# State-space stage: a bound on GpSimd's lead over VectorE, and block factors by tensor-scalar operations

**Profile.** The page is one execution under the profiler, slowest core; times in us unless marked ns, Lnnn a source line. Parts: engine busy times, 40 slices in busy tenths (PEclk is TensorE's granted clock), DMA queues, the critical chain, the costliest instruction groups (busy, mean ns, idle before and its releaser), DMA issues. The chain is left out here.

```text
span 3743.4 us, 50627 instructions
## 1 busy us (share of the span) xinstructions
PE 3272.0 (87%) x16204; PEld 1892.7 (51%) x16204; DVE 2609.0 (70%) x3818; ACT 1655.2 (44%) x4071; POOL 1582.9 (42%) x977
## 2 busy tenths in 40 slices
PE   2788888889898987799999869999999689999998
PEld 1234344444444443466666536666666356666665
DVE  5599999999999999476777545555555255555553
ACT  1464545455454644365566423333333133333332
POOL 1556464556555554000000045444454165555552
PEclk9799999999998999899999979999999799999999
DMA  1466565656565665100110010000000200000000
GB/s 48 166 211 212 192 215 188 211 192 226 177 226 176 223 209 179 54 23 22 34 34 17 25 65 17 17 17 17 17 17 12 70 18 23 22 22 22 22 17 18
DMA packets 146680, 343.51 MB, mean 92 GB/s; under 512 B 14898, under 2 KB 78470, under 8 KB 146582
## 3 DMA queue, kind: packets, MB, share of 16 engines
q1 hardware_dynamic: 138134, 334.02, 26.6%
q10 hardware_dynamic: 8448, 8.39, 0.7%
HBM read 320.87 MB, written 21.50 MB: 91 GB/s over the span
## 5 line engine op out<-in xcount | busy, mean ns | idle before, releaser
L1049 PE MATMUL ps_y<-hb,ident 128*128 128x512 f32 x1024 | 548.9, 663 | 182.1 <-DVE hb L673 180.9
L662 DVE TENSOR_TENSOR_SCAN ps_dA<-ps_dA,hb 128x1024 f32<-128x1024 f32 x256 | 585.6, 2288 | 76.7 <-ACT ps_dA L823 76.7
L560 POOL TENSOR_TENSOR hb<-bcB,du 128x1024 f32<-128x1024 f32 x256 | 597.3, 2358 | 37.7 <-DMA bcB<-bc_scratch 31.2
L1049 PEld LDWEIGHTS ps_y<-hb,ident 128*128 128x128 f32 x1024 | 195.9, 204 | 437.1 <-DVE hb L673 254.2
L1834 POOL TENSOR_TENSOR c_pr<-c_pr,c_inv 128x512 f32<-128x512 f32 (+1 forms) x256 | 233.8, 935 | 384.3 <-DVE c_inv L1959 382.4
L1403 ACT ACTIVATE b_pr<-b_ps_s,b_negmax 128x256 f32<-128x256 f32 (+1 forms) x512 | 263.8, 527 | 166.2 <-DVE b_negmax L1317 164.8
L2317 PE MATMUL c_ps_s<-c_hT,c_w 128*128 128x512 f32 x704 | 322.1, 604 | 17.2 <-DVE c_hid L2025 15.4
L823 ACT ACTIVATE ps_dA<-delta,a_neg 128x511 f32<-128x511 f32 x512 | 329.8, 675 | 0.7
L2077 ACT ACTIVATE c_pr<-c_ps_s,c_negmax 128x256 f32<-128x256 f32 (+1 forms) x512 | 222.0, 449 | 222.0 <-DVE c_negmax L1941 149.5
L673 DVE TENSOR_TENSOR hb<-ps_dA,bcC 128x1024 f32<-128x1024 f32 x256 | 312.0, 1219 | 4.3
L1811 POOL TENSOR_TENSOR c_q_cos<-c_q_cos,c_q_sin 128x1024 f32<-128x1024 f32 x64 | 150.8, 2357 | 311.4 <-DVE c_q_sin L1920 311.4
(11 more groups left out here) (244 smaller groups left out, 6364.9 us busy)
## 6 DMA issues: line engine op xcount, KB each, us to landing
bcB<-bc_scratch SPq DMA_DIRECT2D x256, 512.0 KB, 4.8
bcC<-bc_scratch SPq DMA_DIRECT2D x256, 512.0 KB, 3.9
c_x<-stream_scratch SPq DMA_DIRECT2D x16, 512.0 KB, 5.0
c_xr<-stream_scratch SPq DMA_DIRECT2D x16, 512.0 KB, 4.5
xn<-in_x_dram SPq DMA_DIRECT2D x8, 512.0 KB, 5.1
xr<-in_x_dram SPq DMA_DIRECT2D x8, 512.0 KB, 5.9
x_scratch<-xr SPq DMA_DIRECT2D x8, 512.0 KB, 4.9
b_x<-x_scratch SPq DMA_DIRECT2D x8, 512.0 KB, 4.1
```

Of the source, the lines that this page charges most:

```text
L560: pool.tensor_tensor(hb[:, s % RING, :, :], bcB[:, s % ROWS, :, :], bc(du[:, c % 2, :].unsqueeze(1), [P, NG, T]), ALU.mult)\
L662: dve.tensor_tensor_scan(flat(h_all), flat(h_all), flat(tile), 0.0, ALU.mult, ALU.add)\
L1049: last = pe.matmul(ps_y[:, :], W["ident"][:, :], hb[:, r % RING, i, :], start=False, stop=(g == GROUPS - 1 and i == terms - 1))
```

**Starting point.**

- time, median of 3 runs (lowest to highest): 3743.01 us (3740.74 to 3743.61)
- the profiled execution: own time, span: 3745.46 us, 3743.4 us
- busy in the whole span: PE, DVE, ACT, POOL: 87%, 70%, 44%, 42%
- busy in 680 to 850 us: PE, DVE, ACT, POOL: 152.0, 159.5, 93.1, 92.2 of 170 us
- granted TensorE clock in 680 to 850 us: 0.93
- VectorE's waits in 170 to 1440 us: 31.1 us for ACT (ps_dA), 19.2 and 17.7 us for PE (ps_y, ps_p)
- L131 on 1024 columns, first batch, GpSimd without products: 1226 ns
- L131, L132, L133 on 704 columns, 170 to 1440 us: mean of 28: 1041, 662, 816 ns
- the same three at 797 us, GpSimd still: 0.87, 0.53, 0.53 us

**Task.**

```python
def step(h, inp):                       # state space, 16 states for each of 512 channels
    d_t, u_t, B_t, C_t = inp
    dA = jnp.exp(d_t[:, :, None] * A[None])
    h = dA * h + (d_t * u_t)[:, :, None] * B_t[:, None, :]
    y_t = jnp.einsum('bdn,bn->bd', h, C_t)
    return (h, y_t)
...
def fp4_quant_dequant(x):               # _MID, _GRID: the grid's midpoints and values
    xb = x.reshape(shape[:-1] + (shape[-1] // BLOCK, BLOCK))
    scale = jnp.max(jnp.abs(xb), axis=-1, keepdims=True) / 6.0
    scale = jnp.maximum(scale, jnp.float32(1e-12))
    xn = xb / scale
    idx = jnp.searchsorted(_MID, jnp.abs(xn))
    q = _GRID[idx] * jnp.sign(xn) * scale
    return q.reshape(shape)
...
h = jax.nn.silu(fp4_linear(x, w_gate)) * fp4_linear(x, w_up)
return fp4_linear(h, w_down)
```

**Modification.** GpSimd's product for unit s waits, besides, until VectorE has weighed unit s - 3 (for the first three units of a batch, the last ones of the batch before). And the block factors of the rounding come from tensor-scalar operations with immediate constants, three operations after the reduction instead of four; the tile of constants goes.

```diff
-FP4_PART_STEPS = 9
-def fp4_part(dve, st, rows, blk, work, cst, p, n, part):
+def fp4_part(dve, st, rows, blk, work, p, n, part):
...
     if part == 0:
-        sixth, least, under = (bc(cst[0:p, i:i + 1], [p, g]) for i in range(3))
         st.link(dve.tensor_reduce(amax, blocks, AX.X, ALU.max, apply_absolute_value=True))
-        st.link(dve.tensor_tensor(scale, amax, sixth, ALU.mult))
-        st.link(dve.tensor_tensor(scale, scale, least, ALU.max))
+        st.link(dve.tensor_scalar(scale, amax, 1.0 / 6.0, 1e-12, ALU.mult, ALU.max))
         st.link(dve.reciprocal(inv, scale))
-        return st.done(dve.tensor_tensor(inv, inv, under, ALU.mult))
+        return st.done(dve.tensor_scalar(inv, inv, 1.0 - 2.0 ** -24, None, ALU.mult))
...
-    RING, ROWS = 8, 4
+    RING, ROWS, LEAD = 8, 4, 3
...
                         pool.wait_ge(b_in[s % ROWS].s, b_in[s % ROWS].at(b, landed(s)))
+                        if s >= LEAD:
+                            pool.wait_ge(weighed.s, weighed.at(b, s - LEAD + 1))
+                        elif prev:
+                            pool.wait_ge(weighed.s, weighed.at(b - 1, SCANS + s - LEAD + 1))
                         if s >= RING:
                             pool.wait_ge(summed.s, summed.at(b, s - RING + 1))
```

More of the change, by code:

```diff
@@ L287, in mamba_and_fp4_ffn @@
         tick = sb("tick", [P, 1])
-        cst = sb("cst", [P, 3])
         xn = sb("xn", [P, TT, D])
@@ L330, in mamba_and_fp4_ffn @@
         xr_in = S("a_xr_in", 16)
-        x_steps = S("a_x_steps", TT + 1 + FP4_PART_STEPS)
-        h_steps = S("a_h_steps", TT * FP4_PART_STEPS)
+        x_steps = S("a_x_steps", TT + 1 + FP4_STEPS)
+        h_steps = S("a_h_steps", TT * FP4_STEPS)
         mv_ready = S("a_mv", TT)
@@ L497, in _ @@
             pool.memset(nought[:, :], 0.0).then_inc(s_zero, 1)
-            for i, value in enumerate((1.0 / 6.0, 1e-12, 1.0 - 2.0 ** -24)):
-                pool.memset(cst[:, i:i + 1], value).then_inc(s_zero, 1)
-            pool.wait_ge(s_zero, 9)
+            pool.wait_ge(s_zero, 6)
             def prepare(n, s):
@@ L585, in _ @@
             dve.wait_ge(s_w, 16 * 7)
-            dve.wait_ge(s_zero, 9)
+            dve.wait_ge(s_zero, 6)
             dve.wait_ge(s_aneg, 1)
@@ L612, in prepare @@
                         dve.wait_ge(xn_turned.s, xn_turned.at(n, DC))
-                    last = fp4_part(dve, xs, xn[:, :, :].rearrange("p t d -> p (t d)"), blk_x, work, cst, P, TT * D, part)
+                    last = fp4_part(dve, xs, xn[:, :, :].rearrange("p t d -> p (t d)"), blk_x, work, P, TT * D, part)
                     if part == 2:
@@ L642, in ffn @@
                             dve.wait_ge(h_ready.s, h_ready.at(b, t + 1))
-                        last = fp4_part(dve, hs, rows, blk, work, cst, P, I, s - HIDDEN[t])
+                        last = fp4_part(dve, hs, rows, blk, work, P, I, s - HIDDEN[t])
                         if s == HIDDEN[t] + 2:
@@ L681, in _ @@
             act.wait_ge(s_aneg, 2 + 5 * IC)
-            act.wait_ge(s_zero, 9)
+            act.wait_ge(s_zero, 6)
             def softplus(m, c):
@@ L846, in _ @@
             pe.wait_ge(s_w, 16 * 7)
-            pe.wait_ge(s_zero, 9)
+            pe.wait_ge(s_zero, 6)
             pe.wait_ge(s_aneg, 2 + 5 * IC)
```

**Estimate beforehand.** VectorE was taken to bound the state-space stage, losing 112 us to waits beside GpSimd in eight batches; three quarters of that, 84 us, was expected back, giving 3659 us, range 3622 to 3712 us.

**Outcome.** Run time went down by 2.6%.

| | before | after |
|---|---|---|
| time, median of 4 runs | 3742.8 us | 3644.25 us |
| ratio, 95% interval | | 0.9739 [0.9722, 0.9756] |
| span of the profiled execution | 3743.4 us | 3645.7 us |
| VectorE busy, whole span | 2609.0 us | 2516.7 us |
| VectorE's waits, 130 to 1500 us: for ScalarE (ps_dA), for TensorE (ps_y, ps_p) | 76.7, 23.5, 18.1 us | 91.6, 9.3, 15.8 us |

A forecast was written before the change was run, and what follows sets the result against it.

The forecast's parts named there:

- What bounds the stage: VectorE, with waits for the port in its busy time: State-space stage: VectorE sets the pace, 92 to 94% busy; small operations lose 112 us in eight batches beside GpSimd.
- the sum: Losses of L125, L126, L128 (73 us), L131 (13 us), parts 1 (about 16 us): 102 us in 7.3 batches, 112 in eight.
- One factor operation less takes one possible wait away: Block factors of the rounding: L125 and L126 become one operation, sparing one possible wait; no separate size given.
- The product lies under the scan: GpSimd's 2.3 us product, released by a weighing, runs beside a 2.29 us scan and should end before the block operations.
- bursts can't form: GpSimd's products in the state-space stage: with the new wait, bursts of three can't form; no separate size.
- a lead of two to three units has products ready in time: GpSimd's products for VectorE's scans: a lead of two to three units still has them ready; no size given.
- Three quarters of the loss come back, 84 us: VectorE's small operations in the state-space stage: three quarters of the 112 us lost, 84 us, were expected back.
- TensorE was expected to take some of it back: State-space stage: TensorE, next at 85 to 88% busy, is near enough to take back some gain; no separate size.
- GpSimd's step sizes, du and block scaling still fall where they fall: GpSimd's other work stays unplaced by the wait, a reason to expect only three quarters of the 112 us.
- The way to the other side: additions to delta come late, ScalarE frees xin late, the scans wait: Late exponentials hold up scans: 20 us a batch lost against 14 won, 3790 us; chance of slower 0.07.

**Why the kernel became faster, and where the prediction held.**

**The main cause.** VectorE's small operations of the 4-bit rounding stand still far less while GpSimd multiplies. In these traces some instructions of VectorE waited while a GpSimd instruction ran: multiplications and additions with both inputs in SBUF (0.20 us alone, 2.39 us beside a product), and the tensor-scalar ones (0.19 us alone, 2.38 us beside a product). The scan and the weighing, which take one of their inputs from PSUM, do not mind (means of 2287 to 2288 and 1218 to 1219 ns in every run). Before the change GpSimd ran ahead and caught up in bursts, at any place. The change releases each product by a weighing; VectorE goes on from there with a scan of 2.29 us, and the product, 2.35 us, is in most places over when the sensitive operations come. VectorE's busy time fell by 92.3 us, the time by 98.5 us. The new wait alone, with the four factor operations of the kernel before, saved 72.9 us; the new factor operations alone saved 41.6 us.

How much the rounding operations waited can be added up: for each form, what its instructions took above the shortest duration of that form (for example 0.20 us on 44 columns, 0.87 us for the block product on 704).

| kernel | time above the undisturbed durations | products that start right behind another, of 256 | run time |
|---|---|---|---|
| before | 124 us | 75 | 3742.8 us |
| new factor operations alone | 95 us | 80 | 3701.3 us |
| new wait alone | 49 us | 9 | 3670.05 us |
| the change | 43 us | 9 | 3644.25 us |
| the change, products released by the scan | 170 us | 16 | 3786.55 us |
| before, products cut to a sixteenth | 19 us | 58 (of 0.33 us each) | 3624.09 us |

That it is the place of the product, and not the shorter lead, was shown by moving the release: with the same bound, but released by the scan, so that the product starts where the sensitive operations start, the kernel took 3786.55 us, 142 us more than with the release by the weighing. How much there was to gain was shown by cutting the products to a sixteenth in the kernel before: 3624.09 us, 118.8 us saved, with VectorE's busy time down by 106 us.

The Trainium skill, "SBUF — State Buffer", section "Who interferes with whom", says that VectorE and GpSimd share a pair of ports that one of them holds for a whole instruction while the other blocks, and names VectorE's operations with two SBUF inputs and tensor-scalar ones in a two-port mode as those that contend, and the reduction as one that doesn't. The traces agree: a multiplication on 44 columns took 0.20 us or 2.39 us and a tensor-scalar operation 0.19 us or 2.38 us, while the reduction had a mean of 886 or 887 ns in each run.

**Step by step.**

- *What bounds the stage: VectorE, with waits for the port in its busy time.* Right. The prediction put the waiting at 112 us. The table above has 124 us; the sum had left out two of the factor operations on 64 columns of the input, 9.9 us. Not all of it is waiting for products: with the products cut to a sixteenth 106 us of busy time went and 19 us of waiting stayed, for GpSimd's other instructions, 10 us of it in the two operations that were left out.
- *One factor operation less takes one possible wait away.* Right. The factors alone saved 41.6 us, the wait alone 72.9 us, both 98.5 us. The factor operations on 44 columns fell only from 101.2 to 78.5 us when GpSimd was left free, and over 6 of these 22.7 us are the own time of the operation that is gone.
- *The product lies under the scan.* Right in most places, and shown by moving the release: with the products released by the scan the waiting rose from 43 to 170 us. It is not perfect: the product starts 0.16 us behind the scan and ends just behind it, so the first sensitive operation of a part (the rounding of a row is done in three parts, each between a scan and a weighing) takes 1.07 us instead of 0.87. That bursts can't form was not so everywhere: nine products still start right behind another. That a lead of two to three units has products ready in time held: no scan of the stage waited for a product.
- *Three quarters of the loss come back, 84 us.* Too low: the time fell by 98.5 us, but not because more of the waiting went. That fell from 124 to 43 us, by 81 us, about two thirds and near the 84 us of the forecast. Of two other terms one was left out and one had the wrong sign. The 40 operations that are gone took 0.20 us each by themselves, 8 us. And TensorE was expected to take some of it back; instead VectorE's waits for it fell from 41.6 to 25.1 us, 16.5 us of further gain. (TensorE was also nearer to the limit than the prediction read: 85 to 89% busy over stretches of 170 us, not 85 to 88%.) The granted TensorE clock in the stage was 0.93 before and 0.96 after, and TensorE's busy time there went from 1171 to 1135 us; whether the clock is what shortened the waits was not tested. Against this stand 14.9 us of longer waits for ScalarE, which the last item below explains.
- *GpSimd's step sizes, du and block scaling still fall where they fall.* Right, and some fall worse than before. Several sensitive operations became longer, 24 us together. Two of the groups, 130 to 1500 us, before and then after (with the new wait alone they have means of 1260 and 1639 ns, so it is the wait that moved GpSimd's work onto them):

```profile
L136 DVE TENSOR_TENSOR h<-h,work 128x704 f32<-128x704 f32 x32 | 28.5, 892 | 1.1
...
L132 DVE TENSOR_SCALAR work<-xn 128x1024 uint32<-128x1024 uint32 x7 | 4.9, 694 | 0.2
```

```profile
L130 DVE TENSOR_TENSOR h<-h,work 128x704 f32<-128x704 f32 x32 | 36.1, 1130 | 1.1
...
L126 DVE TENSOR_SCALAR work<-xn 128x1024 uint32<-128x1024 uint32 x7 | 11.5, 1643 | 0.2
```

- *The way to the other side: additions to delta come late, ScalarE frees xin late, the scans wait.* The first half happened and cost nothing. ScalarE waits for the addition once in each of seven batches before it can write xin again (45.4 us in all), and VectorE doesn't wait for ScalarE there. But VectorE's wait for ScalarE grew elsewhere, from 76.7 to 91.6 us, by a way that the prediction had not seen. Below, two rows of the waits after, 170 to 1340 us (who waited for whom: us in total, times, longest), and the timelines of ScalarE and VectorE from unit 12 to 14, after (a unit is one scan and one weighing; a batch has 32).

```profile
ACT xin L742 <- POOL delta L508: 45.4, 7, 6.5
DVE ps_dA L658 <- ACT ps_dA L819: 44.9, 14, 4.9
```

```profile
674.05 1.28 ACT L694 ACT_TABLE_LOAD   x1
...
676.51 1.28 ACT L736 ACT_TABLE_LOAD   x1
...
680.70 0.60 ACT L703 ACTIVATE z<-ps_t 128x512 f32<-128x512 f32 x1 [1.63 <-PE ps_t L853]
...
681.37 1.28 ACT L819 ACT_TABLE_LOAD   x1
...
684.00 2.30 DVE L658 TENSOR_TENSOR_SCAN ps_dA<-ps_dA,hb 128x1024 f32<-128x1024 f32 x1 [2.44 <-ACT ps_dA L819]
```

In unit 12 ScalarE has three table loads, a logarithm, two activations for u and one for z ahead of its next exponentials. Before, VectorE's first rounding part of the input took longer in that unit (its factors, 0.20 us each after the change, took 1.02 and 0.89 us beside GpSimd's addition to delta and du), and the scan of unit 14 waited 0.66 us for ScalarE; now it waits 2.44 us. Over seven batches that makes 12.3 of the 14.9 us. The same wait is 2.21 us with the factors alone and 2.12 us with the new wait alone, so it comes with a faster VectorE and not only with a later GpSimd.

The balance of the profiled executions: 92.3 us of busy time (81 us of it waiting, 8 us the operations that are gone), 16.5 us of waits for TensorE, less 14.9 us of waits for ScalarE, is 93.9 of the 97.7 us between the spans.

**What is left.** Behind the normalisation of the next batch GpSimd comes late, and then its products are free to go one behind the other, since the weighings that they wait for lie behind. Timelines after, 788 to 812 us:

```profile
787.63 4.83 POOL L503 TENSOR_SCALAR xn<-xn,mv,rstd 128x256 f32<-128x256 f32 x4
...
795.79 4.66 POOL L556 TENSOR_TENSOR hb<-bcB,du 128x1024 f32<-128x1024 f32 x2
...
799.12 2.08 DVE L125 TENSOR_TENSOR h<-h,blk_h 128x704 f32<-128x704 f32 x1
```

Two products in a row end at 800.45 us and hold the block product for 1.2 us above its 0.87. In two other batches the first factor operation of that unit was held for 3.76 us. A wait on a weighing bounds how far GpSimd runs ahead; where it is behind, it doesn't place its work.

**What to carry to other kernels.**

Where VectorE sets the pace and tiny operations have means far above their shortest durations, look at GpSimd's timeline in the same microseconds: the difference is waiting, counted as busy. Here it paid to release GpSimd's long instructions by the VectorE instruction just ahead of a long one that has an input in PSUM (72.9 us by itself). A release at the end of that long instruction instead of at its start made the kernel 142 us slower than the change, and 44 us slower than no release at all. Merging two tiny operations pays mostly by the collision it spares: it saved 41.6 us alone and 25.8 us once the products were placed, of which 8 us were the own time of the operations that went.

**What the runs showed of the hardware.**

A waiting VectorE instruction does not always get its turn between two GpSimd instructions. Timelines before, 665 to 682 us:

```profile
669.26 8.40 DVE L125 TENSOR_TENSOR blk_h<-blk_h,cst 128x44 f32<-128x44 f32 x1
677.69 1.30 DVE L126 TENSOR_TENSOR blk_h<-blk_h,cst 128x44 f32<-128x44 f32 x1
...
669.59 1.10 POOL L517 TENSOR_TENSOR delta<-delta,xin 128x512 f32<-128x512 f32 x1
670.64 6.95 POOL L560 TENSOR_TENSOR hb<-bcB,du 128x1024 f32<-128x1024 f32 x3
```

An operation of 0.20 us took 8.40 us: it ended at 677.66 us, with the last of three products, after a product that was running, an addition and the whole burst. In the burst at 786.60 us of the same trace the same two operations got in after one product each (2.39 and 2.27 us). What decides between the two was not found. With the new factor operations alone the longest was 8.48 us; with the products released by the weighing it was 3.76 us, with the products released by the scan 6.06 us.

The wait goes both ways: with the release by the scan, single products took up to 3.35 us instead of 2.35; the longest started while a block product of VectorE was already running.
